# Four norms of a fused block: the inverse root as one power on GpSimd in place of a chain on VectorE

**Profile.** One profiled execution on the slowest core, in us unless ns is written; L12 is line 12 of the kernel. 1 busy time (PEld: TensorE's weight loads), 2 busy tenths in 40 slices (PEclk: granted clock), 3 DMA queues, 4 the chain that ended last, 5 costly groups with the idle time before them and its releaser, 6 DMA issues.

```text
span 111.9 us, 2071 instructions; the slowest of 8 cores (109.5 to 111.9 us)
## 1 busy us (share of the span) xinstructions
PE 99.8 (89%) x729; PEld 83.7 (75%) x729; DVE 79.9 (71%) x230; ACT 59.9 (54%) x134; POOL 33.9 (30%) x73
## 2 busy tenths in 40 slices
PE   6799988698998899799999999899669999889990
PEld 4378878577866577798999989698559897659860
DVE  5355787699658879699999995359886644465761
ACT  5024006947723643458999999447475563313700
POOL 7900018740000000019997877108000063000000
PEclk9999999999999999999999999999999999999999
DMA  2899999920000000000000000000000000000001
GB/s 83 98 281 270 328 316 334 315 111 0 0 0 6 0 0 0 0 3 0 9 0 0 0 0 0 0 6 3 0 0 0 0 6 0 0 0 0 6 0 47
DMA packets 1532, 6.21 MB, mean 56 GB/s; under 512 B 305, under 2 KB 882, under 8 KB 1266
## 3 DMA queue, kind: packets, MB, share of 16 engines
q1 hardware_dynamic: 1378, 5.95, 18.4%
q10 hardware_dynamic: 144, 0.13, 0.4%
HBM read 5.95 MB, written 0.13 MB: 54 GB/s over the span
## 4 chain that ended last, share of the span: by engine, by line
PE 64%; DVE 21%; ACT 7%; issue 4%; DMA 3%; ACTq 0%; DVEq 0%
PE bank L647 13%; PE bank L640 6%; PE bank L480 4%; DMA xs<-in_x 3%; PE bank L642 3%; PE bank L507 3%; PE bank L527 3%; PE bank L714 3%; PE bank L472 2%; PE bank L396 2%; PE bank L756 2%; DVE negmax L1003 2%; PE bank L365 1%; ACT ET L830 1%; DVE stats L1031 1%
## 5 line engine op out<-in xcount | busy, mean ns | idle before, releaser
L340 POOL TENSOR_TENSOR h_s<-ET 128x256 f32<-128x256 f32 x25 | 17.6, 738 | 28.9 <-ACT ET L891 28.3
L365 PE MATMUL bank<-drive_in 128*128 128x256 bf16 x169 | 24.1, 285 | 1.1 <-DVE drive_in L930 1.1
L365 PEld LDWEIGHTS bank<-drive_in 128*128 128x128 bf16 x169 | 17.3, 104 | 3.9 <-DVE drive_in L930 1.1
L1122 DVE TENSOR_TENSOR z_s<-bank,PB 128x1024 f32<-128x1024 f32 (+1 forms) x17 | 18.9, 1154 | 0.0
L891 ACT ACTIVATE ET<-z_s,l2w 128x512 f32<-128x512 f32 x26 | 16.7, 708 | 1.6 <-DVE z_s L1122 1.6
L647 PE MATMUL bank<-h_s,W 128*128 128x256 f32 x64 | 17.2, 380 | 0.1
L640 PE MATMUL bank<-XN_C,W_hi 128*128 128x256 f32 x32 | 12.6, 395 | 0.0
L647 PEld LDWEIGHTS bank<-h_s,W 128*128 128x128 f32 x64 | 10.7, 189 | 0.9 <-issue 0.3
L1003 DVE TENSOR_REDUCE negmax<-bank 128x2 f32<-128x512 f32 (+1 forms) x16 | 8.5, 585 | 2.9 <-PE bank L449 1.9
L640 PE MATMUL bank<-XN_C,W_lo 128*128 128x256 f32 x32 | 9.0, 281 | 0.0
L642 PE MATMUL bank<-XN_lo,W_hi 128*128 128x256 f32 x32 | 8.9, 283 | 0.0
(11 more groups left out here) (268 smaller groups left out, 206.1 us busy)
## 6 DMA issues: line engine op xcount, KB each, us to landing
W<-in_W SPq DMA_DIRECT2D x2, 2048.0 KB, 15.1
exw<-in_exw SPq DMA_DIRECT2D x1, 836.0 KB, 19.2
l3w<-in_l3w SPq DMA_DIRECT2D x1, 304.0 KB, 5.5
l1w<-in_l1w SPq DMA_DIRECT2D x1, 256.5 KB, 5.2
xs<-in_x ACTq DMA_DIRECT2D x1, 128.0 KB, 3.3
out<-XN_T SPq DMA_DIRECT2D x1, 128.0 KB, 1.7
wd<-in_wd SPq DMA_DIRECT2D x1, 64.5 KB, 3.1
wbc<-in_wbc SPq DMA_DIRECT2D x1, 64.0 KB, 2.4
```

Source lines behind the costliest of these rows:

```text
L340: nc.gpsimd.tensor_tensor(h_s[:, f % H_RING, :], g_s[:, f % G_RING, 0, :], g_s[:, f % G_RING, 1, :], ALU.add).then_inc(s_hp, 1)
L365: nc.tensor.matmul(bank[b][:, 0:N], drive_in[:, 0:P], drive_in[:, :], start=True, stop=True)
L1122: nc.vector.tensor_tensor(z_s[:, pair % Z_RING, tiles, :, :], up[:, tiles, :, :].broadcast_to(shape), PB[:, None, :, :].broadcast_to(shape ...
```

**Old kernel.**

- time, median of 3 runs: 113.21 us (112.89 to 113.24)
- span of the profiled execution, slowest core: 111.9 us (cores 109.5 to 111.9)
- TensorE matmuls busy: 99.8 us, 89%
- VectorE busy: 79.9 us, 71%, 230 instructions
- ScalarE busy: 59.9 us, 54%
- GpSimd busy: 33.9 us, 30%, 73 instructions
- chain that ended last: PE 64%, DVE 21%, ACT 7%, issue 4%, DMA 3%

**Computes.**

```python
def _gn(v, G=32, eps=1e-05):
    g = v.reshape(B_, G, C_ // G, H_, W_)
    m = jnp.mean(g, axis=(2, 3, 4), keepdims=True)
    s = jnp.var(g, axis=(2, 3, 4), keepdims=True)
    return ((g - m) / jnp.sqrt(s + eps)).reshape(v.shape)

def _ln_t(v, eps=1e-05):
    m = jnp.mean(v, axis=-1, keepdims=True)
    s = jnp.var(v, axis=-1, keepdims=True)
    return (v - m) / jnp.sqrt(s + eps)

x = _L0_conv_ref(x, ...)                   # attention over pixels
x = x + _L1_conv_ref(_gn(x), ...)          # 8 heads
t = _to_tokens(x)
t = t + _L2_attn_ref(_ln_t(t))             # layer norm 0
t = t + _L2_ffn_ref(_ln_t(t), ...)         # layer norm 1: 8 experts, top-2 gates
t = t + _L3_attn_ref(_ln_t(t), ...)        # layer norm 2: 8 heads, window of 32
t = t + _L3_ffn_ref(_ln_t(t), ...)         # layer norm 3: routed experts
```

**Modification.** GpSimd's ALU operation `pow` raises variance plus epsilon to the power of minus one half in one instruction, once for the group norm and for layer norms 0, 1 and 3. VectorE adds the epsilon and signals `s_var`; GpSimd signals `s_factor` when the factor is there. In layer norm 1 the rest of the rounded input (`rest_of_xn`) now comes straight behind the variance.

```diff
@@ gpsimd
+                link(nc.gpsimd.memset(minus_half[:, :], -0.5))
+                pool.wait_ge(s_var, NORM_COUNT["l0"])
+                nc.gpsimd.tensor_tensor(grstd[:, :], gvar[:, :], minus_half[:, 0:1], ALU.pow).then_inc(s_factor, 1)
+
+                def factor(k):
+                    pool.wait_ge(s_var, NORM_COUNT[k])
+                    nc.gpsimd.tensor_tensor(rstds[k][:, :], varps[k][:, :], minus_half[:, :], ALU.pow).then_inc(s_factor, 1)
...
+                factor(0)
+                factor(1)
                 for f in range(FT):
...
+                factor(3)
@@ vector, group norm
-                nc.vector.tensor_copy(gm[:, 0:1], bank[0][:, 0:1])
-                link(nc.vector.tensor_scalar(gv[:, 0:1], bank[0][:, 0:1], bank[0][:, 0:1], 0.5, ALU.mult, ALU.mult))
-                link(nc.vector.scalar_tensor_tensor(vneg[:, 0:1], bank[0][:, 1:2], -0.5, gv[:, 0:1], ALU.mult, ALU.add))
-                for step in rsqrt_steps(1):
-                    link(step())
-                nc.vector.tensor_scalar(XN_C0[:, :], R_C[:, :], gm[:, 0:1], rstd[:, 0:1], ALU.subtract, ALU.mult).then_inc(s_xn0, 1)
+                link(nc.vector.tensor_copy(gm[:, 0:1], bank[0][:, 0:1]))
+                link(nc.vector.tensor_tensor(gv[:, 0:1], gm[:, 0:1], gm[:, 0:1], ALU.mult))
+                nc.vector.tensor_tensor(gvar[:, :], bank[0][:, 1:2], gv[:, 0:1], ALU.subtract).then_inc(s_var, 1)
+                dve.wait_ge(s_factor, NORM_COUNT["l0"])
+                nc.vector.tensor_scalar(XN_C0[:, :], R_C[:, :], gm[:, 0:1], grstd[:, :], ALU.subtract, ALU.mult).then_inc(s_xn0, 1)
@@ vector, moments
+                    if k in NORM_COUNT:
+                        nc.vector.tensor_scalar(varps[k][:, :], mvs[k][:, :, 1], 1e-5, None, ALU.add).then_inc(s_var, 1)
@@ vector, layer_norm
-                    link(nc.vector.tensor_scalar(vneg[:, 0:NT], mv[:, :, 1], 1e-5, -0.5, ALU.add, ALU.mult))
-                    for step in rsqrt_steps(NT):
-                        link(step())
                     dve.wait_ge(s_R[k], 1)
+                    dve.wait_ge(s_factor, NORM_COUNT[k])
@@ vector, layer norm 1
-                nc.vector.reciprocal(rinv2[:, :], rowsum2[:, :]).then_inc(s_ri2, 1)
-                dve.wait_ge(s_ri2, 1)
+                link(nc.vector.reciprocal(rinv2[:, :], rowsum2[:, :]))
...
-                link(nc.vector.tensor_scalar(vneg[:, 0:NT], mvs[1][:, :, 1], 1e-5, -0.5, ALU.add, ALU.mult))
...
-                steps = rsqrt_steps(NT)
-                for step in steps[:2]:
-                    link(step())
                 rest_of_xn(1)
-                for step in steps[2:]:
-                    link(step())
-                link(nc.vector.reciprocal(gate[:, 5, :], rstd[:, 0:NT]))
+                dve.wait_ge(s_factor, NORM_COUNT[1])
+                link(nc.vector.reciprocal(gate[:, 5, :], rstds[1][:, :]))
```

More of the change, by code:

```diff
@@ L157, in build @@
         rms_eps = sb("rms_eps", [P, NT])
+        gvar, grstd = sb("gvar", [P, 1]), sb("grstd", [P, 1])
+        minus_half = sb("minus_half", [P, NT])
+        varps = {k: sb(f"var{k}", [P, NT]) for k in (0, 1, 3)}
+        rstds = {k: sb(f"rstd{k}", [P, NT]) for k in (0, 1, 3)}
         stats, mvs = sb("stats", [P, NT, 6]), [sb(f"mv{k}", [P, NT, 2]) for k in range(4)]
@@ L202, in build @@
             "scoresT", "exp", "PV", "o_low_kept", "o_high_kept", "o_turned", "o_scaled", "oT", "oT_kept", "y"))
-        s_bn, s_R, s_xn, s_xT, s_xc = ([sem(f"ln{k}_{n}") for k in range(4)] for n in (
-            "stats", "residual_kept", "xn", "xnT", "xn_C"))
+        s_bn, s_R, s_xT, s_xc = ([sem(f"ln{k}_{n}") for k in range(4)] for n in (
+            "stats", "residual_kept", "xnT", "xn_C"))
+        s_xn = {k: sem(f"ln{k}_xn") for k in (0, 2, 3)}
         s_xl = {k: sem(f"ln{k}_xn_rest") for k in FFN_NORMS}
+        s_var, s_factor = sem("norm_variance"), sem("norm_factor")
+        NORM_COUNT = {"l0": 1, 0: 2, 1: 3, 3: 4}
         s_w1h, s_w1l, s_wgh, s_wgl, s_exh, s_exl = (sem(n) for n in (
             "W1_rounded", "W1_rest", "Wg_rounded", "Wg_rest", "experts_rounded", "experts_rest"))
-        s_S2, s_E2, s_ri2, s_O2, s_r2 = (sem("l2_" + n) for n in ("scores", "exp", "rinv", "O", "r_centred"))
+        s_S2, s_E2, s_O2, s_r2 = (sem("l2_" + n) for n in ("scores", "exp", "O", "r_centred"))
         s_lg, s_gap, s_ge, s_p, s_pb, s_pbs = (sem("l2_" + n) for n in ("logits", "gap", "gap_exp", "gates", "gate_rows", "gate_rows_kept"))
@@ L1040, in layer_norm @@
                     mv = mvs[k]
-                    link(nc.vector.tensor_scalar(vneg[:, 0:NT], mv[:, :, 1], 1e-5, -0.5, ALU.add, ALU.mult))
-                    for step in rsqrt_steps(NT):
-                        link(step())
                     dve.wait_ge(s_R[k], 1)
+                    dve.wait_ge(s_factor, NORM_COUNT[k])
                     for t in range(NT):
-                        nc.vector.tensor_scalar(XN_T[k][:, t, :], R[k][:, t, :], mv[:, t, 0:1], rstd[:, t:t + 1],
+                        nc.vector.tensor_scalar(XN_T[k][:, t, :], R[k][:, t, :], mv[:, t, 0:1], rstds[k][:, t:t + 1],
                                                 ALU.subtract, ALU.mult).then_inc(s_xn[k], 1)
@@ L1090, in _ @@
                 for t in range(NT):
-                    nc.vector.tensor_scalar(gate[:, 0, t:t + 1], top2[:, t, 1:2], top2[:, t, 0:1], rstd[:, t:t + 1],
+                    nc.vector.tensor_scalar(gate[:, 0, t:t + 1], top2[:, t, 1:2], top2[:, t, 0:1], rstds[1][:, t:t + 1],
                                             ALU.subtract, ALU.mult).then_inc(s_gap, 1)
```

**Predicted.** The prediction took a chain of dependent small operations around each norm to bound the kernel; 0.9 us for three norms plus 0.5 us ahead of the gates made 1.4 us off 113.21 us, or 111.8 us, range 111.0 to 113.3 us.

**After the run.** Run time went down by 1.7%.

The changed kernel takes 111.04 us (median of 4 runs, 110.96 to 111.39) against 113.05 us for the kernel before (median of 4 runs too): a ratio of 0.983, with an interval of 0.980 to 0.986. The medians differ by 2.0 us. The forecast was 111.8 us, with a range of 111.0 to 113.3 us.

What follows compares the result with a forecast made beforehand.

Steps and rivals of the forecast that it cites:

- A chain of dependent small operations around each norm sets the time: Around each norm: dependent VectorE statistics, inverse root and tile, then waiting TensorE; 1.53 us from epsilon to tile at layer norm 0.
- A power of 0.3 to 0.5 us and 0.21 us for the way to GpSimd, so 0.6 us less for each norm: At each norm: VectorE step 0.17 us, hand-over, power, return 0.1 us; about 0.9 us in place of 1.53 us.
- The filling matmuls cut the gain to 0.9 us for three norms: Group norm and two layer norms: gain capped at TensorE's idle time behind unchanged filling, 0.3 plus 0.6 us.
- There is such a limit at all: Ahead of each turn: TensorE takes the normalized tile only when its filling matmuls are through, so not all gain reaches the end.
- Layer norm 1 gives 0.5 us, because VectorE reaches the rest of the input sooner, and the expert stage keeps it: Norm ahead of the gates: gate rows, for which TensorE waited 0.61 us, come about 0.5 us sooner; full TensorE behind keeps it.
- The way to a slower kernel, a long routine or code to be fetched: GpSimd power takes 1.3 us, not 0.4; four norms lose 1.2 us, kernel 114.4 us; chance of slower by over 0.3%: 0.13.

**Why the prediction was right, and where a term and a reason of it were wrong.**

The main cause: in four norms, each alone on the path, six dependent VectorE steps on one or two columns were replaced by one GpSimd power with a hand-over on either side (one column at the group norm, two at layer norms 0, 1 and 3). At layer norm 0 this takes the way from the epsilon step to the normalized tile from 1.53 to 1.08 us. The stretches of the four norms became 0.49, 0.46, 0.51 and 0.48 us shorter (medians of eight cores), together 1.94 us, and every other stretch kept its length within 0.01 us. The kernel went from 113.05 to 111.04 us.

- **A chain of dependent small operations around each norm sets the time.** Right. Between the norms nothing moved, so no engine lost what it had gained.
- **A power of 0.3 to 0.5 us and 0.21 us for the way to GpSimd, so 0.6 us less for each norm.** The mechanism was right, the sizes were off in both directions. The power takes 0.70 us on two columns and 0.58 us on one. The way to GpSimd is 0.08 us at layer norm 0; the 0.21 us had been read from an operation that started 0.21 us behind its releaser with three waits in front of it. Together 0.45 us less from the epsilon step to the tile, not 0.6 us.
- **The filling matmuls cut the gain to 0.9 us for three norms.** This is the term that was wrong. Ahead of the tensor work on each normalized tile, TensorE runs a fixed number of matmuls whose results nobody reads, and the gain was taken to be no more than its idle time behind them (0.3 us at the group norm, 0.6 us at layer norms 0 and 3 together). The three norms gave 0.49 + 0.46 + 0.48 = 1.43 us. When six filling matmuls fewer ran at each of the three places, the changed kernel took the same 93.6 us from the group mean on, so they took nothing away. The idle time was the wrong measure, because the next matmul may start before the shown end of the one ahead. At layer norm 0 of the changed kernel the 20 filling matmuls are shown from 34.28 to 36.63 us, and the turn starts at 36.58 us with no idle time. The Trainium skill, in the section on the TensorE instruction of "Perfetto Trace Analysis", says that the end of a TensorE instruction is estimated from its size and not observed; the trace agrees, by this overlap of 0.05 us. Filling matmuls start 0.109 us apart (20 of them in 2.35 us, less the 0.285 us that one is shown to last, over 19 steps). Counted by starts, the room before the change was 38.28 - 35.53 - 20 x 0.109 = 0.57 us at layer norm 0, where the row of the turn shows 0.41 us of idle time. On core 5 of the kernel before:

```profile
35.53 2.35 PE L365 MATMUL bank<-drive_in 128*128 128x256 bf16 x20
...
38.28 0.59 PE L591 MATMUL bank<-ident,XN_T 128*128 128x128 f32 x2 [0.41 <-DVE XN_T L1046]
...
96.88 2.56 PE L365 MATMUL bank<-drive_in 128*128 128x256 bf16 x22
99.63 0.59 PE L591 MATMUL bank<-ident,XN_T 128*128 128x128 f32 x2 [0.18 <-DVE XN_T L1046]
```

In the same way it was 0.49 us at the group norm, just what that norm gained. At layer norm 3 it was 0.35 us, and the first turn came 0.35 us sooner; but that stage ends with the second turn, which waits for VectorE's second tile, and it came 0.48 us sooner.

- **There is such a limit at all.** Right, and it is near. With a multiplication in place of the power GpSimd takes 0.20 us and each factor comes about 0.5 us sooner (0.4 us at the group norm), yet the kernel took 110.61 us and gained only 0.52 us more from the group mean on (four times 0.5 us would be 2.0 us): in three norms TensorE had to finish its filling first. With six of the filling matmuls left out as well at these three places it took 109.73 us. With the power, the first normalized tile is ready within 0.13 us of the end of the filling at all three places. That it fits so closely is luck.
- **Layer norm 1 gives 0.5 us, because VectorE reaches the rest of the input sooner, and the expert stage keeps it.** The size was right (0.51 us), and so was that it is kept: with the power in this norm alone, the gate rows came 0.52 us sooner and the expert stage kept its 25.44 us. The reason given was wrong. With the rest of the input taken first, and no power, the rest came 0.4 us sooner, but TensorE's matmul on it for the logits still started 1.16 us behind the epsilon step, the gate rows came no sooner, and the kernel took 113.06 us. It is the factor: with the power in this norm alone, its reciprocal starts 1.01 us behind the epsilon step in place of 1.87 us, and then VectorE waits 0.37 us for the logits from TensorE. A factor that comes 0.49 us sooner still, by the multiplication, left this stretch at 4.41 us, so the logits set its limit.
- **The way to a slower kernel, a long routine or code to be fetched.** It did not happen. The first power, at the group norm, takes 0.58 us, starts 0.15 us behind VectorE's last step, and VectorE's next operation starts 0.04 us behind it. The Trainium skill, section "Instruction dispatch" of the "GPSIMD Engine Reference", gives about 6 us for the first call of a kernel freshly loaded into GpSimd's instruction memory; no such gap shows in this trace.

The sum came out at 1.4 us, for 1.95 us measured inside the cores. The limit by the filling matmuls took 0.9 us off the three norms that nothing took off in the runs, and the price of the power, put too low, made up for 0.4 us of that (1.8 us expected without the limit, 1.43 us measured). That the forecast came this near is in part luck.

The timeline of the changed kernel's group norm, core 3, shows the first power, and the projection behind 18 filling matmuls:

```profile
13.19 2.13 PE L383 MATMUL bank<-drive_in 128*128 128x256 bf16 x18
...
13.76 0.16 DVE L989 TENSOR_TENSOR gvar<-bank,gv 128x1 f32<-128x1 f32 x1
14.07 0.58 POOL L306 TENSOR_TENSOR grstd<-gvar,minus_half 128x1 f32<-128x1 f32 x1 [8.25 <-DVE gvar L989]
14.69 0.41 DVE L991 TENSOR_SCALAR XN_C<-R_C,gm,grstd 128x256 f32<-128x256 f32 x1 [0.77 <-POOL grstd L306]
15.15 0.73 PEld L450 LDWEIGHTS bank<-l1w,XN_C 128*128 128x128 f32 x4
```

**What to carry to other kernels.**

A chain of dependent operations on one or two columns costs its number of steps (0.2 us each here), so a single instruction on an idle engine may win even when that instruction is four times as long as one step and needs two hand-overs. Before counting a gain, ask what else ends the wait: matmuls that only fill the time can set a floor, and the floor is read from their starts and their spacing, not from the idle time behind their shown ends, which was 0.16 us too short at each place here. When the start and the end of a run vary by more than the effect, compare stretches inside the cores; here the medians of stretches that a change left alone repeat within about 0.02 us from kernel to kernel, with one exception of 0.22 us that stays unexplained (the windowed attention, in the kernel with the power in layer norm 1 alone).

**What the runs showed of the hardware that was not expected.**

- A power on GpSimd on 128 partitions takes 0.58 us for one column and 0.69 to 0.73 us for two; a multiplication of the same shapes takes 0.19 and 0.20 us. So the power costs 0.4 to 0.5 us more than the multiplication, and most of that is there with one column already.
- The two hand-overs around it, VectorE to GpSimd and back, cost 0.19 us together at layer norm 0 (0.08 and 0.11 us), about as much as one more dependent step on VectorE.
- At the group norm the way to GpSimd was 0.15 us (13.92 to 14.07 us), twice that of layer norm 0. What differs there was not tried.
- Leaving out six filling matmuls at three places, which left TensorE idle for 0.61 us at layer norm 0, did not lower the clock between the norms: it was granted in full on all eight cores up to the last matmul. It fell to half behind it, on some cores of every kernel; in five of the eight executions with less filling one core's mean was 0.987 to 0.992 by that, while in the other kernels none was below 0.994. In the two that were profiled this went with the long store of the output.
